# A two-batch attention kernel: the first stores wait for the first stacks, and two stack loads move behind a row move

## The chip, the cores and the metric

The kernel runs on one core of a Trainium2 chip. The metric is the device time in microseconds. Its engines are called PE (TensorE), DVE (VectorE), ACT (ScalarE), POOL (GpSimd) and SP (SyncE, which here only issues transfers).

## The reference

For x of 2 x 1024 x 256 and styles s1, s2 of 2 x 256 each, with 16 heads of 16 columns:

```python
x1 = normalise(x * s1)                      # mean and variance over the 256 columns
q  = heads(x1 @ q_weight.T * q_dc)          # *_dc = rsqrt(sum(weight^2 * style^2) + 1e-8)
k  = heads(x1 @ k_weight.T * k_dc)
v  = x1 @ v_weight.T * v_dc * s2
attn = softmax(q @ k^T * 16 ** -0.5)
out = (attn @ heads(v)) @ w_weight.T * w_dc + v @ u_weight.T * u_dc
return x + out
```

All of it is in float32.

## The kernel before

The 16 heads of each of the 2 batches are taken in 4 groups of 8 heads (128 rows of q or k), and each group in 4 pairs of heads: pairs 0 to 15. A product q k^T of full precision is made in one pass of 48 rows: each of q and k is split into a high and a low piece (`hi`, `lo`), and a **stack** (`qst`, `kst`, four slots, pair p in slot p % 4) interleaves three pieces of each of the 16 columns. The two heads of a pair stand at rows 0 and 64.

Scores are computed twice. In the first pass (`score_chunk`, L916: query blocks against 512 keys, 32 chunks a pair) DVE takes the maximum of every row (L588). When a pair's 32 chunks are done, DVE splits the negated maxima, PE turns them into rows (the **turn**, L889), ACT copies them to `mT` (L733), and SP moves them into rows 48 and 49 of the pair's `qst` (the **row move**, `move_mrow`, L314). In the second pass (`scores`, L896) PE computes the scores with those rows, so that they come out less the maximum; ACT takes exp (L740), and PE weighs the values (L946). The chunks of pair p + 1 run among the second pass of pair p.

How the stacks come about: ACT writes the q or k of a group to `lo` (L710), DVE splits off `hi`, and DVE or POOL subtract. SP stores the pieces to DRAM (`store_pieces`, L296; two transfers for q and two for k, 3,072 KB in all), and loads each pair's stacks back (`load_stacks`, L307; four transfers of 192 KB). ACT may overwrite `lo` for the next group when the stores have landed. Only pair 0's stacks come from SBUF directly (`first_stack`): SP moves those of head 0 (L288), ACT those of head 1 (L676), 12 transfers of 32 KB each. Their arrival is counted for each half of the 1024 columns, 96 for the six transfers of a half:

```python
if p == 0 and quarter == 0:
    pe.wait_ge(first_loaded[Q][half], 96)
    pe.wait_ge(first_loaded[K][kc], 96)
elif r == 0:
    pe.wait_ge(stack_loaded[p % SLOTS], ...)
```

In the opening PE fills units (projections; four banks in turn) between chunks: each step is four chunks and two fills. Steps begin at 28.83 (chunks of block 0) and the step of block 8, the first that needs the second half of q, is at 48.82; block 16, the first of pair 1, is at 62.18. The last three steps have warm-up matmuls (L774) in place of fills. The first scores of the second pass are at 71.32.

SP's order after the opening is a list of events, sorted by a planned step; `turn_step[p]` is the step of pair p's turn, `qk_step(g, m)` that of the last projection of group g. An event only sets the place in SP's queue; what it waits for is in the functions above. The event of a row move is `turn_step[p] + 0.3`. After the first pair of groups, the attention output of a group is multiplied by reciprocals, which SP spreads to `lo` (`spread`, L348) and POOL applies (L482).

Of the kernel before, what the change touches and what calls it, by code (L numbers as in the profile page):

```python
# [16 lines left out]
Q, K, V, W, U = range(5)  # L17
# [16 lines left out]
def cond_attention(nc: bass.Bass, x, cond, wq, wk, wv, ww, wu, out):  # L34
# [7 lines left out]
    PG = HG // 2  # L42
    PAIRS = G * PG
    HEADS = 2 * PAIRS
    C = S // 512
    STEPS = TB
# [22 lines left out]
    with ExitStack() as ctx:  # L69
# [3 lines left out]
        def sem(name):  # L73
            return ctx.enter_context(nc.semaphore(name))
# [61 lines left out]
        first_loaded = [[sem(f"first_loaded{m}{c}") for c in range(C)] for m in range(2)]  # L136
# [35 lines left out]
        turn_step, copy_ahead = {0: -2.0}, {}  # L172
# [44 lines left out]
        def block_step(k):  # L217
            return (k - BLOCKS - LEAD) / 2

        def qk_units(g):  # L220
            return C if g == 0 else 2 * C
# [21 lines left out]
        def qk_step(g, m):  # L243
            return step_of[("qk", g, m, qk_units(g) - 1)]

        def spread_step(g):

            ready = max(STEPS * PG * (g + 1) - (0 if g < G - 1 else STEPS) + 6.0, qk_step(G - 1, K) + 3.0)
            if g == G - 1:
                return ready + 0.9  # L250
            return next(turn + 0.5 + 0.5 * g for turn in sorted(turn_step.values()) if turn + 0.5 >= ready)
# [5 lines left out]
        def _(sp):  # L257
# [25 lines left out]
            def first_stack(hd, m, c, split):  # L283
                stack, pieces = ((qst, Q_PIECES), (kst, K_PIECES))[m]
                col = slice(c * 512, (c + 1) * 512)
                sp.wait_ge(lo_ready, split)
                for i, piece in enumerate(pieces):
                    sp.dma_start(stack[64 * hd + i:64 * hd + HEAD_ROWS:3, 0, col],  # L288
                                 (hi, lo)[piece][hd * D:(hd + 1) * D, m, col]).then_inc(first_loaded[m][c], 16)

            def store_pieces(g, m):
                src, pieces = ((Q_PIECES, K_PIECES)[m]), (hi, lo)
                sp.wait_ge(lo_ready, 4 + split_index(g, m) - 1 if g else 4)
                for piece in (HI, LO):
                    to = [i for i, x in enumerate(src) if x == piece]
                    sp.dma_start(piece_dram[m][g, :, to[0]:to[-1] + 1],  # L296
                                 pieces[piece][:, m:m + 1].to_broadcast([P, len(to), S])).then_inc(stored[g][m], 16)
# [51 lines left out]

            for m, c, split in ((Q, 0, 1), (K, 0, 2), (K, 1, 3), (Q, 1, 4)):  # L350
                first_stack(0, m, c, split)
            for m in (Q, K):
                store_pieces(0, m)

            events = [(turn_step[p] + 0.3, "mrow", p) for p in range(PAIRS)]
            events += [(block_step(0) + 0.1 * p, "stacks", p) for p in range(1, PG)]
            events += [(max(STEPS * (p - 3) + 0.3, qk_step(p // PG, K) + 3.1), "stacks", p) for p in range(PG, PAIRS)]
            events += [(qk_step(g, m) + (3.0 if g > 1 else 6.0), "pieces", (g, m)) for g in range(1, G) for m in (Q, K)]
            events += [(turn_step[4] + 0.4, "x", b) for b in range(B)]
            events += [(STEPS * (p + 1) + 1.5, "output", p) for p in range(PAIRS - 1)]  # L360
            for g in range(G):
                at = STEPS * PG * (g + 1) - (0 if g < G - 1 else STEPS)
                events += [(at + 2.5, "sums", g), (at + 6.0, "reciprocals", g), (spread_step(g), "spread", g)]
# [32 lines left out]
        def _(pool):  # L396
# [97 lines left out]
            events += [(3.3, "roots", 2), (5.3, "roots", 3)]  # L494
            events += [(0.1 * i + (step_of[("wu", i, 0)] + 0.4 if b else 0.2), "scale", (i, b)) for b in range(B) for i in range(2)]
            events += [(spread_step(g) + 4.2, "normalise", g) for g in range(G - 1)]
            events += [(step_of[unit] + 0.9, "add", unit) for unit in rest if unit[0] in ("skip", "att")]
            for _, what, v in sorted(events, key=lambda e: e[0]):
                if what == "low":
                    split_low(*v)  # L500
                if what == "roots":
                    inverse_roots(v)
                    norm_apply(v)
                if what == "scale":
                    scale_weights(*v)
                if what == "normalise":
                    normalise(v)
                if what == "add":
                    add_output(*v)
# [3 lines left out]
        def _(dve):  # L513
# [103 lines left out]
            for _, what, v in sorted(events, key=lambda e: e[0]):  # L617
                if what == "chunk":
                    reduce_chunk(v)
                if what == "split":  # L620
                    split_first(*v)
                if what == "stats":
                    dve.wait_ge(x_styled, (v - TB) // (TB // 2) + 1)
                    tile_stats(v)
                if what == "high":
                    g, m = v
                    taken(dve, "qk", g, m, 2 * C - 1)
                    split_high(m, slice(0, S))
                if what == "reciprocals":
                    reciprocals(v, HG - 2 * (v == G - 1))  # L630
# [23 lines left out]
        def _(act):  # L654
# [30 lines left out]
            def empty(n, unit):  # L685
# [12 lines left out]
                if kind == "qk":  # L698
                    _, g, m, c = unit
                    n_col = S // qk_units(g)  # L700
                    if g < HH:
                        act.wait_ge(dcoef_ready, 1)
                    else:
                        act.wait_ge(dcoef_ready, 2)
                    if g and c == 0:
                        act.wait_ge(stored[g - 1][m], 32)
                    if g == 1 and c == 0:
                        for half in range(C):
                            act.wait_ge(first_loaded[m][half], 96)
                    last = nc.scalar.activation(lo[:, m, c * n_col:(c + 1) * n_col], ps[:, bank, 0:n_col], ACT.Copy,  # L710
                                                scale=dcoef[:, m, g // HH, g % HH:g % HH + 1])
# [355 lines left out]
```

## Time and profile before

| | us |
|---|---|
| median of 3 timed runs (lowest, highest) | 443.19 (441.91, 452.46) |
| the profiled execution's own time | 448.03 |
| its span | 446.2 |
| PE busy | 424.8 (95%) |
| DVE busy | 357.9 (80%) |
| ACT busy | 321.5 (72%) |
| POOL busy | 80.1 (18%) |

The span runs from the first to the last instruction of the profiled execution. Matmuls are pipelined and their ends are modelled, so a busy PE is not a PE at its peak. The granted clock is a share of 2.4 GHz: 1.00 is that level, 0.50 is 1.2 GHz. A transfer's time to landing is counted from the start of its issue.

### The profile page before, as it was taken

The page shows a single profiled execution, that of the slowest core. Times are in us where ns is not written, and L with a number is a line of the kernel's source. Part 1 is how long each engine was busy: PE and PEld are TensorE (multiplying, and loading weights), DVE is VectorE, ACT ScalarE, POOL GpSimd, SP SyncE. Part 2 cuts the span into 40 slices and gives each one's busy share as a digit, 9 for nine tenths or more (in the row PEclk, how much of TensorE's full clock was granted, in tenths as well). Part 3 has the DMA queues.
Part 4 walks back from the last instruction along what each step waited for, and adds up shares of the span by engine and source line. Part 5 has one row for each costly group of instructions (what it writes and reads, how often), then busy time and mean ns, then how long its engine had stood idle before and what let it go on. Part 6 is the DMA issues. An engine that isn't in the chain of part 4 may idle for free.

```text
span 446.2 us, 10950 instructions
## 1 busy us (share of the span) xinstructions
PE 424.8 (95%) x4442; PEld 224.9 (50%) x4442; DVE 357.9 (80%) x632; ACT 321.5 (72%) x648; POOL 80.1 (18%) x73
## 2 busy tenths in 40 slices
PE   5999699999999999999999999989999999998987
PEld 4756365454545445454444454534444444444445
DVE  5656389998989899999898999988898989883024
ACT  2321155588888888888888888867888888878860
POOL 5409046870000002020000020215111113000000
PEclk9996698899999999999999999998999999979999
DMA  8326933330302055245021221384030413000013
GB/s 246 108 47 240 221 60 143 143 73 15 74 15 76 14 192 141 93 147 150 17 62 26 71 92 75 119 180 108 5 83 7 105 33 84 27 13 3 19 48 106
DMA packets 17592, 38.83 MB, mean 87 GB/s; under 512 B 4970, under 2 KB 8298, under 8 KB 17286
## 3 DMA queue, kind: packets, MB, share of 16 engines
q1 hardware_dynamic: 16326, 36.69, 28.6%
q10 hardware_dynamic: 1216, 1.44, 1.4%
q8 instruction: 35, 0.57, 0.6%
q14 instruction: 15, 0.12, 0.1%
HBM read 19.92 MB, written 14.93 MB: 78 GB/s over the span
## 4 chain that ended last, share of the span: by engine, by line
PE 84%; DMA 5%; DVE 5%; ACT 4%; issue 1%; SPq 0%; ACTq 0%
PE ps L946 27%; PE ps L916 19%; PE ps L896 14%; PE ps L810 10%; PE ps L803 5%; DVE mx L588 3%; PE ps L955 3%; ACT prob L740 3%; PE ps L820 2%; DMA Wr<-in_L_cond_q_weight_dram 2%; DMA qst<-lo 2%; PE ps L774 2%; DMA qst<-mT 1%; ACT WUT L720 1%; PE ps L889 1%
## 5 line engine op out<-in xcount | busy, mean ns | idle before, releaser
L588 DVE TENSOR_REDUCE mx<-ps 128x1 f32<-128x512 f32 x512 | 318.2, 681 | 45.7 <-PE ps L916 44.1
L740 ACT ACTIVATE prob<-ps 128x512 f32<-128x512 f32 x512 | 270.4, 604 | 49.7 <-PE ps L896 46.4
L916 PE MATMUL ps<-kst,qst 48*128 48x512 f32 x512 | 168.9, 454 | 5.8 <-DMA qst<-lo 5.0
L896 PE MATMUL ps<-qst,kst 50*128 50x512 f32 x512 | 169.9, 448 | 3.1 <-DMA qst<-mT 2.1
L946 PE MATMUL ps<-prob,vv 128*32 128x256 f32 x2048 | 138.8, 389 | 2.1 <-ACT prob L740 2.1
L916 PEld LDWEIGHTS ps<-kst,qst 48*128 48x128 f32 x512 | 76.9, 192 | 61.9 <-DVE mx L588 32.5
L896 PEld LDWEIGHTS ps<-qst,kst 50*128 50x128 f32 x512 | 78.5, 189 | 38.1 <-ACT prob L740 27.8
L946 PEld LDWEIGHTS ps<-prob,vv 128*32 128x32 f32 x2048 | 54.1, 110 | 66.5 <-issue 37.4
L478 POOL TENSOR_TENSOR lo<-lo,hi 128x1024 f32<-128x1024 f32 x6 | 14.2, 2372 | 183.6 <-DVE hi L552 183.6
L491 POOL TENSOR_TENSOR X<-X,Wsc 128x256 f32<-128x256 f32 x16 | 11.7, 732 | 70.3 <-ACT Wsc L728 70.3
L710 ACT ACTIVATE lo<-ps,dcoef 128x256 f32<-128x256 f32 (+1 forms) x28 | 14.1, 503 | 13.1 <-PE ps L803 9.4
L715 ACT COPY vv<-ps 128x256 f32<-128x256 f32 x16 | 5.9, 373 | 20.7 <-PE ps L803 16.7
L803 PE MATMUL ps<-xT,WT 128*128 128x256 f32 (+1 forms) x48 | 16.4, 483 | 0.9 <-DVE xT L567 0.7
L810 PE MATMUL ps<-xT,WT 128*32 128x256 f32 x256 | 17.1, 385 | 0.0
L774 PE MATMUL ps<-identb 128*128 128x128 bf16 x174 | 13.8, 243 | 1.9 <-POOL identb L403 1.9
L774 PEld LDWEIGHTS ps<-identb 128*128 128x128 bf16 x174 | 12.5, 111 | 2.9 <-POOL identb L403 1.9
L610 DVE RECIPROCAL den<-den 128x64 f32<-128x64 f32 (+1 forms) x4 | 2.1, 518 | 14.6 <-DMA den<-denominators 14.6
L803 PEld LDWEIGHTS ps<-xT,WT 128*128 128x128 f32 x48 | 9.2, 202 | 6.3 <-issue 4.2
L803 PE MATMUL ps<-WT,xT 128*128 128x256 f32 x32 | 11.8, 524 | 0.0
L635 DVE RECIPROCAL hi<-ob 128x512 f32<-128x512 f32 x1 | 3.4, 3352 | 10.3 <-ACT ob L683 10.3
L810 PEld LDWEIGHTS ps<-xT,WT 128*32 128x32 f32 x256 | 6.7, 109 | 8.4 <-ACT lo L710 3.7
L683 ACT COPY ob<-ps 128x512 f32<-128x512 f32 x16 | 9.4, 589 | 1.2 <-PE ps L946 1.2
(76 smaller groups left out, 244.4 us busy)
## 6 DMA issues: line engine op xcount, KB each, us to landing
qst<-q_pieces SPq DMA_DIRECT2D x30, 192.0 KB, 4.1
kst<-k_pieces SPq DMA_DIRECT2D x30, 192.0 KB, 4.3
q_pieces<-hi SPq DMA_DIRECT2D x4, 1024.0 KB, 4.2
k_pieces<-hi SPq DMA_DIRECT2D x4, 1024.0 KB, 4.4
X<-in_x_dram SPq DMA_DIRECT2D x4, 512.0 KB, 8.6
q_pieces<-lo SPq DMA_DIRECT2D x4, 512.0 KB, 4.9
k_pieces<-lo SPq DMA_DIRECT2D x4, 512.0 KB, 5.7
X<-in_x_dram SPq DMA_DIRECT2D x2, 1024.0 KB, 6.1
```

What stands on the lines that cost most here:

```text
L478: nc.gpsimd.tensor_tensor(lo[:, m], lo[:, m], hi[:, m], ALU.subtract).then_inc(lo_ready, 1)
L491: nc.gpsimd.tensor_tensor(X[:, t], X[:, t], yb[:, n % 4], ALU.add).then_inc(y_added, 1)
L588: nc.vector.tensor_reduce(mx[:, p % 2, 2 * r + hd:2 * r + hd + 1], ps[:, q % MAX_BANKS], AX.X, ALU.max).then_inc(chunk_taken, 1)
L710: last = nc.scalar.activation(lo[:, m, c * n_col:(c + 1) * n_col], ps[:, bank, 0:n_col], ACT.Copy, scale=dcoef[:, m, g // HH, g % HH:g % H ...
L740: last = nc.scalar.activation(prob[:, v % 4, c, hd], ps[:, bank], ACT.Exp, scale=SCALE)
L774: nc.tensor.matmul(ps[:, bank, 0:P], identb[:], identb[:], start=True, stop=True)
L803: last = nc.tensor.matmul(ps[:, bank, 0:n_col], left, right, start=(a == 0), stop=(a == len(pairs) - 1))
L810: last = nc.tensor.matmul(ps[row:row + 32, bank, 0:n_col], left[:, row:row + 32], right, start=(a == 0), stop=(a == len(pairs) - 1), tile_ ...
L896: last = nc.tensor.matmul(ps[:, bank], kst[rows(hd, ROWS), p % SLOTS, s * P:(s + 1) * P].bitcast(F32R), qst[rows(hd, ROWS), p % SLOTS, c * ...
L916: nc.tensor.matmul(ps[:, q % MAX_BANKS], qst[rows(hd, HEAD_ROWS), p % SLOTS, qt * P:(qt + 1) * P].bitcast(F32R), kst[rows(hd, HEAD_ROWS), ...
L946: last = nc.tensor.matmul(ps[row:row + VW, PV_BANK, col], vv[:, b * TB + s, 2 * (p % (HH * PG)) + hd], prob[:, v % 4, c, hd, col], start=( ...
L955: last = nc.tensor.matmul(ps[:, LAST_BANKS[i // 2], i % 2 * H:(i % 2 + 1) * H], left, right, start=(first and a == 0 and i % 2 == 0), stop ...
```

## The change

After the transfers of pair 0's stacks and ahead of the stores of group 0, SP waits until the six transfers of q's second half have landed. The loads of pairs 4 to 15 no longer stand at a step of their own where the projections set it, but 0.9 steps behind the first turn that follows. Nothing else is changed; line numbers after the first added function are 3 or 4 higher.

```diff
--- before.py
+++ after.py
@@ -243,6 +243,9 @@
         def qk_step(g, m):
             return step_of[("qk", g, m, qk_units(g) - 1)]
 
+        def behind_turn(step):
+            return next(turn + 0.9 for turn in sorted(turn_step.values()) if turn >= step)
+
         def spread_step(g):
 
             ready = max(STEPS * PG * (g + 1) - (0 if g < G - 1 else STEPS) + 6.0, qk_step(G - 1, K) + 3.0)
@@ -349,12 +352,13 @@
 
             for m, c, split in ((Q, 0, 1), (K, 0, 2), (K, 1, 3), (Q, 1, 4)):
                 first_stack(0, m, c, split)
+            sp.wait_ge(first_loaded[Q][C - 1], 96)
             for m in (Q, K):
                 store_pieces(0, m)
 
             events = [(turn_step[p] + 0.3, "mrow", p) for p in range(PAIRS)]
             events += [(block_step(0) + 0.1 * p, "stacks", p) for p in range(1, PG)]
-            events += [(max(STEPS * (p - 3) + 0.3, qk_step(p // PG, K) + 3.1), "stacks", p) for p in range(PG, PAIRS)]
+            events += [(max(STEPS * (p - 3) + 0.3, behind_turn(qk_step(p // PG, K) + 3.1)), "stacks", p) for p in range(PG, PAIRS)]
             events += [(qk_step(g, m) + (3.0 if g > 1 else 6.0), "pieces", (g, m)) for g in range(1, G) for m in (Q, K)]
             events += [(turn_step[4] + 0.4, "x", b) for b in range(B)]
             events += [(STEPS * (p + 1) + 1.5, "output", p) for p in range(PAIRS - 1)]
```

How this moves instructions on SP's queue. The first place is the opening: the transfers of pair 0 (L288 before), the stores (L296) and pair 1's loads (L307). Before:

```order
L288 DMA qst<-lo 16x512
L296 DMA q_pieces<-hi 128x2x1024 [waits lo_ready]
L296 DMA q_pieces<-lo 128x1024
L296 DMA k_pieces<-hi 128x2x1024 [waits lo_ready]
L296 DMA k_pieces<-lo 128x1024
L307 DMA qst<-q_pieces 48x1024 [waits stored00]
```

and with the change:

```order
L291 DMA qst<-lo 16x512
L299 DMA q_pieces<-hi 128x2x1024 [waits lo_ready,first_loaded01]
L299 DMA q_pieces<-lo 128x1024
L299 DMA k_pieces<-hi 128x2x1024 [waits lo_ready]
L299 DMA k_pieces<-lo 128x1024
L310 DMA qst<-q_pieces 48x1024 [waits stored00]
```

The order is the same; the first store has one wait more.

The second place is behind the stores of group 3's k, ahead of the row move of pair 10 (L314 before, L317 now). The loads are those of pair 12, `lo<-reciprocals` is `spread`. Before:

```order
L296 DMA k_pieces<-lo 128x1024
L307 DMA qst<-q_pieces 48x1024 [waits stored30,bank_filled]
L307 DMA qst<-q_pieces 48x1024
L307 DMA kst<-k_pieces 48x1024 [waits stored31]
L307 DMA kst<-k_pieces 48x1024
L314 DMA qst<-mT 2x8x128 [waits bank_taken]
L314 DMA qst<-mT 2x8x128
L348 DMA lo<-reciprocals 128x1x1024 [waits stored31,stored30,rec_stored]
L348 DMA lo<-reciprocals 128x1x1024 [waits rec_stored]
```

and with the change:

```order
L299 DMA k_pieces<-lo 128x1024
L317 DMA qst<-mT 2x8x128 [waits bank_taken]
L317 DMA qst<-mT 2x8x128
L351 DMA lo<-reciprocals 128x1x1024 [waits stored31,stored30,rec_stored]
L310 DMA qst<-q_pieces 48x1024 [waits stored30,bank_filled]
L310 DMA qst<-q_pieces 48x1024
L310 DMA kst<-k_pieces 48x1024 [waits stored31]
L310 DMA kst<-k_pieces 48x1024
L351 DMA lo<-reciprocals 128x1x1024 [waits rec_stored]
```

The four loads of pair 12 moved behind the row move and behind the first spread. At the same place of group 2 the loads of pair 8 moved behind the row move of pair 6; those of pair 4 and all others kept their places. No other engine's instructions moved.

## Rows read from the trace of the kernel before

**Rows 1.** The page's part 4: the last chain of work, by engine.

```profile
PE 84%; DMA 5%; DVE 5%; ACT 4%; issue 1%; SPq 0%; ACTq 0%
```

**Rows 2.** The chain of waits, opening: start us, us, what.

```profile
40.21 1.33 ACTq L676
...
41.57 7.21 DMA qst<-lo
```

**Rows 3.** The timeline of PE, opening: start, us, operation, [idle before <- releaser].

```profile
41.83 1.99 PE L803 MATMUL ps<-WT,xT 128*128 128x256 f32 x8
48.82 1.29 PE L916 MATMUL ps<-kst,qst 48*128 48x512 f32 x4 [4.99 <-DMA qst<-lo]
...
56.76 0.87 PE L916 MATMUL ps<-kst,qst 48*128 48x512 f32 x4
...
62.18 0.87 PE L916 MATMUL ps<-kst,qst 48*128 48x512 f32 x4
...
71.32 0.50 PE L896 MATMUL ps<-qst,kst 50*128 50x512 f32 x2
```

**Rows 4.** The timeline of SP's queue, opening; the duration is that of issuing.

```profile
37.10 0.58 SPq L296 DMA_DIRECT2D q_pieces<-hi  x1
...
48.48 0.77 SPq L307 DMA_DIRECT2D kst<-k_pieces  x2
...
53.28 0.89 SPq L307 DMA_DIRECT2D kst<-k_pieces  x2
64.78 1.48 SPq L314 DMA_DIRECT2D qst<-mT  x2
```

**Rows 5.** Group of `qst` on SP, 35.0 to 35.8: issue ns, and landing.

```profile
L288 SPq DMA_DIRECT2D qst<-hi x1: 506/506/506, 35.3 to 35.3; - x1
...
DMA to landing us min/median/max: 1.9/1.9/1.9
```

**Rows 6.** Group of `k_pieces`, issued at 39.3: landing, us after issue.

```profile
DMA to landing us min/median/max: 9.2/9.2/9.2
```

**Rows 7.** Group of `kst` on SP, issued at 48.8: landing, us after issue.

```profile
DMA to landing us min/median/max: 4.9/4.9/4.9
```

**Rows 8.** Stretches: length, busy us of PE, PEld, DVE, ACT, POOL; clock, DMA, GB/s.

```profile
42.00:43.00 1.00, 1.00 (x5) 0.89 (x6) 1.00 (x3) 0.00 (x1) 1.00 (x2) 1.00 1.03 410
41.80:47.60 5.80, 2.03 (x10) 1.44 (x8) 2.39 (x4) 1.02 (x3) 3.08 (x2) 1.00 1.01 325
47.70:54.40 6.70, 5.58 (x16) 3.59 (x16) 2.48 (x4) 0.91 (x3) 0.00 (x0) 0.51 0.91 200
68.20:74.90 6.70, 6.59 (x55) 4.16 (x54) 6.33 (x12) 3.06 (x7) 4.30 (x4) 1.00 0.17 65
75.00:81.70 6.70, 6.40 (x31) 2.80 (x29) 6.64 (x17) 3.62 (x8) 5.30 (x5) 0.51 0.66 262
300.40:303.60 3.20, 3.20 (x22) 1.24 (x24) 1.29 (x2) 1.79 (x4) 0.73 (x1) 0.51 0.99 183
```

**Rows 9.** The timeline of SP's queue, row moves (L314) and stack loads (L307).

```profile
226.38 1.35 SPq L314 DMA_DIRECT2D qst<-mT  x2
...
248.63 1.36 SPq L314 DMA_DIRECT2D qst<-mT  x2
...
292.55 0.77 SPq L307 DMA_DIRECT2D kst<-k_pieces  x2
293.46 1.36 SPq L314 DMA_DIRECT2D qst<-mT  x2
...
319.03 1.37 SPq L314 DMA_DIRECT2D qst<-mT  x2
```

**Rows 10.** The timeline of PE at the row move of pair 10.

```profile
296.42 0.96 PE L916 MATMUL ps<-kst,qst 48*128 48x512 f32 x4
298.83 0.46 PE L896 MATMUL ps<-qst,kst 50*128 50x512 f32 x1 [1.45 <-DMA qst<-mT]
```

**Rows 11.** The chain of waits at the row move of pair 15.

```profile
409.51 1.98 DMA qst<-mT
```

## Prediction, made before the change was run

> **What bounds the kernel now.** The chain that ended last comes first: 84% of it is TensorE (PE in the rows) and only 5% is DMA [rows 1]. So a transfer costs time only where PE stands and waits for it, and I looked for those places in PE's waits and in its timeline. Two places touch what the change moves.
>
> In the opening PE stands 4.99 us before the score chunk at 48.82, waiting for the first stack's last piece, `qst<-lo` [rows 3]. The chain says which transfer that is: ScalarE's second issue of the last group of `first_stack` starts at 40.21, its third at 41.57, and the third takes 7.21 us to land, at 48.78 [rows 2]. SP's own transfer of the same kind, issued before any store, took 1.9 us [rows 5]. In between lie the four stores of group 0's pieces (3,072 KB), issued from 37.10 on; the last of them, issued at 39.3, took 9.2 us [rows 4, 6], so it landed at 48.5, together with the late piece. The DMA engines moved 325 GB/s at a share of 1.01 in this stretch [rows 8]: they are full.
>
> Ahead of group 3 (pairs 12 to 15) SP loads the stacks of pair 12 just ahead of the row move of pair 10: the K loads are issued at 292.55, the row move at 293.46 [rows 9]. PE finished the chunks ahead of the first probability scores at 297.38 (296.42 + 0.96) and stood 1.45 us for `qst<-mT` [rows 10]. A late row move elsewhere took 1.98 us to land [rows 11]; this one lands at 298.7, 4.5 us after its second half is issued.
>
> Both stops are followed by a slow stretch: the granted clock was 0.51 (the 1.2 GHz level) from 47.7 to 54.4 and from 300.4 to 303.6 [rows 8].
>
> **Part one, the added wait.** It adds no DMA. SP waits with the stores until all six pieces of Q's second half have landed. Queued behind it on SP: the four stores and then the loads of pairs 1, 2 and 3.
>
> When does it release? ScalarE's third issue no longer meets the stores: an issue before them took 0.51 us [rows 5] instead of the 1.33 of [rows 2], so it starts at about 40.21 + 0.55 = 40.8 and lands 2 us later, 42.8. If the slow issue stays, it is 41.57 + 1.9 = 43.5. I take 43.0. PE reaches this wait at 41.83 + 1.99 = 43.82 [rows 3], so its 4.99 us go, in either case. With them goes the slow stretch: from 48.82 to the chunk at 56.76 are two steps in 7.94 us, and the next two, at full clock, took 62.18 - 56.76 = 5.42, so slowness cost 2.5 us [rows 3]. PE would come to the chunk of 62.18 at 43.82 + 4 x 2.71 = 54.7, 7.5 us early.
>
> What is late next is exactly that chunk: it is the first one of pair 1, and needs pair 1's stacks from the stores. The first store moves from 37.10 to 43.0. The last one landed 48.5 - 37.1 = 11.4 us after the first issue; without ScalarE's 96 KB among them (0.3 us at 325 GB/s) 11.1, so 54.1. The K load can be issued only then; it followed at 48.48, and its second half, issued at 48.8, took 4.9 us [rows 4, 7], so the stacks were complete 5.3 us after the store. That makes 59.4 or 59.5. **PE then waits 54.7 to 59.5, 4.8 us: the stop is moved, not removed.** The bounds: at the 200 GB/s of [rows 8] the 3,072 KB take 15.4 us instead of the 9.5 at 325, and the stacks are there at 65.4; at the best rate there, 410 GB/s, and with no lag, they take 7.5, and the stacks are there at 43.0 + 7.5 + 4.9 = 55.4. I stay at 59.5, because the same bytes go in the same order.
>
> The gain there is 62.18 - 59.5 = 2.7 us if nothing else changes. But a stop of 4.8 us is nearly the old one of 4.99, which was followed by 2.5 us of slowness. I charge it again: 0.2 us remain. By rows 8 a clock fall does not need a stop at all: from 75.0 to 81.7 it was 0.51, after a stretch at 1.00 with PE busy for 6.59 of 6.70 us. The Trainium skill (TensorE: Matmul & The Clock Gate, The HAM clock gate) says that the default state is throttled and activity releases it. By that rule a moved stop brings its slow stretch along and the sum is 0.2; by the row at 75.0, where a busy engine fell too, the fall may also be tied to something else, and the sum is up to 2.7.
>
> Others that wait for the stores: ScalarE may overwrite `lo` for group 1 only when they have landed. Q's, half of the bytes, land at about 48.5; PE fills the first Q unit in the step that begins at 43.82, at about 46.5, and wants its bank again four fills later, near 51. K's land at 54.1; its first unit is filled near 52, and its bank is wanted after 55, when PE stands anyway. The last load is issued 5.6 us later than the 53.28 of today, at 58.9, ahead of the first row move, which came 2.6 us after the chunk of 62.18 and comes at 62.1 or later [rows 3, 4]. These cost nothing; pairs 2 and 3 are used only after 71.32.
>
> **Part two, the moved loads.** Pairs 8 and 12 load behind the row moves of pairs 6 and 10. Four DMAs (768 KB) change places with two of 8 KB each, and at pair 12 also with the first `lo<-reciprocals`; no instruction is added. Pair 4 stays. The row move's release does not move: it waits for ScalarE's copy of the turn, and is issued at 293.46. But Q's 384 KB are no longer among the K store's bytes, so the store lands near 291, and K's 384 KB are no longer ahead. Landing then costs between the 1.98 us of [rows 11] and the 4.5 of today. I take 2 us, since the DMA engines have nothing else then: 294.15 + 2 = 296.2, 1.2 us before PE's 297.38.
>
> What it is worth: row moves follow each other by 248.63 - 226.38 = 22.25 us, but 319.03 - 293.46 = 25.57 here [rows 9]. So **3.3 us**, of which 1.45 are the stop that is credited to the row and the rest the slow stretch and its edges. At pair 8 PE doesn't stop today, so nothing is gained. Cover of the later loads: pair 12's stacks are first read some 2 us ahead of the row move at 319.03, and would land by 307 even at 10 us. The second `lo<-reciprocals` falls behind 768 KB; GpSimd needs it at about 304 and its product only near the end.
>
> **Sum.** Profiled execution 448.03 (span 446.2): -0.2 - 3.3 = 444.5. The median of the three timed runs is 443.19, 4.8 us below it, for reasons that the trace doesn't show; I take the same difference from it: **439.7 us**. About 2%, 8.9 us, is what a measurement of this kernel tells from no change.
>
> **Rivals.**
> 1. *The stop moves, but no slow stretch follows it* (or the one at 75.0, which cost about as much, goes). For: the fall at 75.0 came to a busy engine. Against: the falls at 47.7 and 300.4 both followed stops. 2.7 + 3.3 = 6.0: 437.2 us.
> 2. *The stacks come early.* Stores that meet no other traffic run at the fast bound: the chunk starts at 55.4, PE stops for 0.7 us, no slow stretch follows. 62.18 - 55.4 = 6.8, with 3.3 that is 10.1: 433.1; half way 435. Against: the same bytes in the same order took 11.4 us.
> 3. *The row moves don't gain.* In the timed runs the row may arrive in time already (they are 4.8 us shorter than the profiled one), or it stays late. 0.2 us or nothing: 443 us.
> 4. *Slower: the stores starve pair 1.* If the delayed stores run at the slow bound, the stacks come at 65.4, 3.2 us after the old time of that chunk, with 2.5 us of slowness behind it. Less the 3.3 of part two this is 2.4 us slower: 445.6. It decides from a landing after 63.0 (62.18 + 3.3 - 2.5) on. For it: 5.9 us of delay against a reserve of 8.5 (48.8 + 4.9 to 62.18) that PE's own gain eats up. Against: such a rate is seen only in the loads.
> 5. *The added wait does nothing*, because ScalarE's pieces are slow by themselves. Then its rows before the stores would be slow too. Part two alone: 439.9, within the forecast.
>
> **How the numbers follow.** Forecast 0.46, rival 1 0.21, rival 2 0.09, rival 3 0.14, rival 4 0.07, rival 5 0.03. Predicted 439.7. The range goes from 434.4 (half of rival 2) to 444.0 (all of rival 3); outside it lie rival 4 and part of rival 2, and errors of size. Faster by over 2% means below 434.3: the greater part of rival 2 and a rival 1 in which two slow stretches go, 0.09. Slower by over 2% means above 452: 0.01. Within 2%: 0.90.
>
> **What would show it.** No PE stop before the chunk near 44; SP's first store at about 43; a new PE stop of 4 to 5 us for `kst<-k_pieces` before the first chunk of pair 1, at about 55 to 59.5, and a granted clock near 0.5 behind it; first probability score at about 71. The row move of pair 10 lands 2 us after its issue, PE doesn't wait for it, and the distance to the next is 22.2 us. Wrong would be: no stop at 55 (rival 2), full clock behind it (rival 1), a row move that still takes over 3 us (rival 3), or a first probability score after 74 (rival 4).

## The result, and the profile after

The changed kernel took 441.27 us (median of 20 runs, 436.82 to 445.7) beside 447.87 us of the kernel before (20 runs): a ratio of 0.986, 95% interval 0.9819 to 0.9901. That is within 2%. The forecast was 439.7 us in a range of 434.4 to 444.0, and a gain of 3.5 us; the gain is 6.6 us by these medians. Two of the first three runs of the kernel before (median 443.19) had been low ones.

The executions of one and the same kernel spread over some 10 us. The ratios given with the results leave out an execution that is over 1.5% above the fastest of its kernel, the means below take every one, and where the two disagree the difference lies in the longest executions and settles nothing. The mean is 448.44 us for the kernel before (89 executions, from all series) and 442.21 for the change (26), a difference of -6.2 us, +- 1.3 (95%, from the spread of the executions alone).

The profiled execution of the change has a span of 443.8 us and took 445.6; the one before had 446.2 and 448.03 us, so that this pair differs by only 2.4 us. PE's timeline in the opening:

```profile
32.08 0.73 PE L920 MATMUL ps<-kst,qst 48*128 48x512 f32 x4
...
45.40 0.98 PE L920 MATMUL ps<-kst,qst 48*128 48x512 f32 x4
...
54.33 1.99 PE L807 MATMUL ps<-xT,WT 128*128 128x256 f32 x8
60.44 1.29 PE L920 MATMUL ps<-kst,qst 48*128 48x512 f32 x4 [4.12 <-DMA kst<-k_pieces]
...
72.04 0.50 PE L900 MATMUL ps<-qst,kst 50*128 50x512 f32 x2
```

The stop of 4.99 us at block 8 [rows 3] is gone: block 8's chunks start at 45.40, right behind the fills ahead of them. In its place PE stops 4.12 us ahead of 60.44, the first chunks of pair 1, and what it waits for is now `kst<-k_pieces`. SP's queue there:

```profile
39.71 0.59 SPq L291 DMA_DIRECT2D qst<-lo  x1
44.97 0.38 SPq L299 DMA_DIRECT2D q_pieces<-hi  x1
...
46.95 1.29 SPq L299 DMA_DIRECT2D k_pieces<-lo  x1
...
55.34 0.88 SPq L310 DMA_DIRECT2D kst<-k_pieces  x2
```

The first store waits from the last `qst<-lo` to 44.97. The chain of waits says how long each transfer took (start us, us, what):

```profile
42.32 0.61 ACTq L680
...
42.96 1.99 DMA qst<-lo
...
46.95 8.38 DMA k_pieces<-lo
...
55.69 4.71 DMA kst<-k_pieces
```

ScalarE's third transfer lands in 1.99 us instead of the 7.21 of [rows 2]; its issue ahead costs 0.61 instead of 1.33. The K store takes 8.38 us from issue, the K load behind it 4.71.

The stretches, as in [rows 8] (behind the length comes PE's busy time; the clock is third from the right):

```profile
59.20:65.90 6.70, 5.46 (x26) 3.59 (x27) 2.48 (x4) 0.73 (x2) 1.01 (x2) 0.50 0.98 194
66.00:76.10 10.10, 10.01 (x91) 6.41 (x88) 8.76 (x15) 3.53 (x7) 4.78 (x4) 1.00 0.17 66
76.30:83.00 6.70, 6.39 (x35) 2.74 (x39) 6.64 (x17) 3.63 (x8) 5.19 (x6) 0.50 0.66 260
```

The slow stretch behind the stop moved with it, from 47.7 to 59.2. The one at 75.0 [rows 8] is at 76.3.

At the row move of pair 10, first SP's queue, then PE:

```profile
287.60 0.47 SPq L299 DMA_DIRECT2D k_pieces<-lo  x1
294.31 1.35 SPq L317 DMA_DIRECT2D qst<-mT  x2
295.78 0.66 SPq L351 DMA_DIRECT2D lo<-reciprocals  x1
296.54 2.05 SPq L310 DMA_DIRECT2D qst<-q_pieces  x2
...
316.54 1.38 SPq L317 DMA_DIRECT2D qst<-mT  x2
```

```profile
293.61 0.38 PE L893 MATMUL ps<-identf,mpc 128*32 128x128 f32 x2
...
297.27 0.49 PE L900 MATMUL ps<-qst,kst 50*128 50x512 f32 x1
```

PE has no wait for `qst<-mT` there any more, and the next row move follows at 316.54, 22.23 us later, where it was 25.57 [rows 9].

### The profile page after: what moved, and what is told of

It is laid out like the page before. It is cut to its first block, busy times and chain, and to the rows that moved or that the text cites. A ratio compares the mean times of both kernels' runs of the same rounds, so it can differ in the third digit from the quotient of the medians.

```text
span 443.8 us, 10951 instructions
## 1 busy us (share of the span) xinstructions
PE 425.3 (96%) x4442; PEld 227.5 (51%) x4442; DVE 357.9 (81%) x632; ACT 321.4 (72%) x648; POOL 80.3 (18%) x73
## 4 chain that ended last, share of the span: by engine, by line
PE 83%; DMA 6%; DVE 5%; ACT 4%; issue 1%; SPq 1%; ACTq 0%
PE ps L950 27%; PE ps L920 19%; PE ps L900 15%; PE ps L814 10%; DVE mx L592 3%; PE ps L959 3%; ACT prob L744 3%; PE ps L807 3%; PE ps L778 2%; PE ps L824 2%; DMA k_pieces<-lo 2%; DMA Wr<-in_L_cond_q_weight_dram 2%; DMA kst<-k_pieces 1%; PE ps L784 1%; PE ps L802 1%
## 5 line engine op out<-in xcount | busy, mean ns | idle before, releaser
L482 POOL TENSOR_TENSOR lo<-lo,hi 128x1024 f32<-128x1024 f32 x6 | 14.2, 2373 | 189.1 <-DVE hi L556 189.1
L778 PE MATMUL ps<-identb 128*128 128x128 bf16 x174 | 16.2, 267 | 1.9 <-POOL identb L407 1.9
L778 PEld LDWEIGHTS ps<-identb 128*128 128x128 bf16 x174 | 14.8, 125 | 3.2 <-POOL identb L407 1.9
L461 POOL TENSOR_SCALAR X<-X,mv,rstd 128x256 f32<-128x256 f32 x8 | 9.7, 1225 | 0.2
```

What stands on the lines that cost most here:

```text
L482: nc.gpsimd.tensor_tensor(lo[:, m], lo[:, m], hi[:, m], ALU.subtract).then_inc(lo_ready, 1)
L778: nc.tensor.matmul(ps[:, bank, 0:P], identb[:], identb[:], start=True, stop=True)
```

## Experiments

**1. Only the added wait.**

```diff
-... max(STEPS * (p - 3) + 0.3, behind_turn(qk_step(p // PG, K) + 3.1)), "stacks", p) ...
+... max(STEPS * (p - 3) + 0.3, qk_step(p // PG, K) + 3.1), "stacks", p) ...
```

> The change with the stack loads of pairs 8 and 12 back ahead of the row moves: only the added wait on SP. Theory A (the stop in the opening is moved, not removed, and the row moves are worth 3.3 us by themselves): no stop of PE near block 8, a stop of about 4 us for kst<-k_pieces before the first chunk of pair 1, and the stop of about 1.5 us for qst<-mT at pair 10 is still there; the opening gives 0 to 2.7 us, so 0.5% below the kernel before at most. Rival B (the timed gain of 6.3 us comes mostly from the opening): 4 to 6 us below the kernel before.

444.84 us (median of 12), ratio 0.9985 (0.994 to 1.0031). PE's waits in the opening and at pair 10:

```profile
32.45 0.73 PE L920 MATMUL ps<-kst,qst 48*128 48x512 f32 x4
...
59.96 1.29 PE L920 MATMUL ps<-kst,qst 48*128 48x512 f32 x4 [3.17 <-DMA kst<-k_pieces]
...
71.96 0.50 PE L900 MATMUL ps<-qst,kst 50*128 50x512 f32 x2
```

```profile
299.46 0.47 PE L900 MATMUL ps<-qst,kst 50*128 50x512 f32 x1 [1.04 <-DMA qst<-mT]
```

Both stops are where theory A puts them: 3.17 us for pair 1's K stack, and 1.04 for the row of pair 10. By this ratio the wait is worth 0.7 us, in an interval that holds nothing as well as 2 us; experiment 5 shows how far a single series can be trusted, and experiment 9 repeats this one.

**2. Only the moved loads.**

```diff
-            sp.wait_ge(first_loaded[Q][C - 1], 96)
```

> The change without the added wait: only the loads of pairs 8 and 12 behind the row moves. Theory A: the 5 us stop at block 8 is there as before, the distance from the row move of pair 10 to the next falls from 25.6 to 22.2 us, and the time is 3.3 us (0.7%) below the kernel before. Rival B: less than 2 us below it. Rival C (the row move of pair 10 is late only because of how the profiled execution ran): no difference in the timed runs.

442.47 us (6 runs), ratio 0.9868 (0.9791 to 0.9946). The stop at block 8 is there (4.92 us), the one at pair 10 is gone:

```profile
44.68 1.29 PE L919 MATMUL ps<-kst,qst 48*128 48x512 f32 x4 [4.92 <-DMA qst<-lo]
```

```profile
288.55 1.36 SPq L317 DMA_DIRECT2D qst<-mT  x2
...
310.81 1.38 SPq L317 DMA_DIRECT2D qst<-mT  x2
```

The distance of the row moves is 22.26 us, as expected. The ratio gives a gain of 5.9 us in an interval from 2.4 to 9.4, so the expected 3.3 are neither shown nor refuted by this series; experiment 10 repeats it.

**3. Pair 1's K stacks from SBUF.** Six transfers of 64 KB, issued by SP where it would only wait.

```diff
+            for hd in range(2):
+                row = (2 + hd) * D
+                for i, piece in enumerate(K_PIECES):
+                    sp.dma_start(kst[64 * hd + i:64 * hd + HEAD_ROWS:3, 1, :],
+                                 (hi, lo)[piece][row:row + D, K, :]).then_inc(second_loaded, 16)
             sp.wait_ge(first_loaded[Q][C - 1], 96)
...
-                for m in (Q, K):
+                for m in (Q, K) if p != 1 else (Q,):
```

PE and ScalarE wait for `second_loaded` where they need it, and the counts of slot 1's stacks are 32 lower.

> The change, and the K stacks of pair 1 are made like those of pair 0, by six transfers of 64 KB from hi and lo, issued by SP in the time in which it waits; only the Q stacks of pair 1 still go through DRAM. Theory A (PE stands for the K store and the K load behind it, 8.4 + 4.7 us): the stop before the first chunk of pair 1 falls from 4.1 us to under 1, and with it goes the slow stretch of 6.8 us at 0.50, which costs 2.5 us; the time is 4 to 6.5 us below the change. Rival D (the DMA engines are full, so whatever is loaded comes as late): PE stands as long as in the change, now for the Q stacks, and the time is that of the change within 1 us.

439.16 us (6 runs), ratio 0.9823 (0.9756 to 0.9889). PE's stop ahead of pair 1 is 1.20 us instead of 4.12, and there is no slow stretch between 42.0 and 72.4:

```profile
31.97 0.73 PE L931 MATMUL ps<-kst,qst 48*128 48x512 f32 x4
...
58.02 0.82 PE L931 MATMUL ps<-kst,qst 48*128 48x512 f32 x4 [1.20 <-issue]
...
67.12 0.50 PE L908 MATMUL ps<-qst,kst 50*128 50x512 f32 x2
```

```profile
42.00:58.00 16.00, 14.42 (x64) 9.61 (x64) 13.31 (x22) 7.35 (x28) 6.83 (x5) 1.00 0.91 272
58.00:72.40 14.40, 14.18 (x120) 9.20 (x120) 13.61 (x23) 5.60 (x13) 10.10 (x10) 1.00 0.58 163
```

For these 1.20 us the profile names no releaser ("issue"). The times say what they were: pair 1's second Q load is issued at 52.7 and lands 5.2 us later, at 57.9, and the chunk starts at 58.02:

```profile
L311 SPq DMA_DIRECT2D qst<-q_pieces x1: 1164/1164/1164, 52.7 to 52.7; - x1
...
DMA to landing us min/median/max: 5.2/5.2/5.2
```

From block 0's chunks to the first probability score it is 35.15 us, where the change has 39.96. So most of the second stop was the trip of K through DRAM, and what is left of it is, by these times, the trip of Q. Rival D falls: the six direct transfers got through, and the Q stacks came early enough for a stop of 1.2 us, not 4.1. Of the 4.8 us in the profile 3.1 (+- 2.2) are in the means; expected were 4 to 6.5.

**4. The moved stop filled with warm-up matmuls.**

```diff
             for k in range(0, BLOCKS + LEAD, 2):
+                if k == BLOCKS:
+                    pe.wait_ge(chunk_taken, 2 * k - MAX_BANKS + 1)
+                    warm_up(60, 0)
```

> The change, with 60 warm-up matmuls (3.6 us at full clock) in the moved stop, ahead of the first chunk of pair 1. Theory E (a stop costs itself and a slow stretch behind it): the stop stays the same in length but is filled, the granted clock stays 1.00 up to 75 us, and the first probability score comes 1 to 2 us earlier; the time is 1 to 2 us below the change. Rival F (the fall of the clock is not tied to the stop): the clock falls all the same, and the warm-up matmuls cost nothing or up to 1 us.

440.24 us (6 runs), ratio 0.9862 (0.9802 to 0.9922). The filler took the stop's place:

```profile
51.20 3.51 PE L778 MATMUL ps<-identb 128*128 128x128 bf16 x60
54.84 0.80 PE L920 MATMUL ps<-kst,qst 48*128 48x512 f32 x4
...
63.91 0.50 PE L900 MATMUL ps<-qst,kst 50*128 50x512 f32 x2
```

```profile
28.00:66.00 38.00, 37.45 (x268) 26.25 (x267) 32.53 (x54) 11.82 (x39) 18.54 (x14) 1.00 0.57 157
```

The granted clock is 1.00 from 28 to 66: with the stop filled, no slow stretch came behind it. It did not stay there up to 75 us, as expected: the next slow stretch begins at 67.3 us, 3.4 us behind the first score, where the change's begins at 76.3, 4.3 us behind it. The distance from block 0 (28.26) to the first score is 35.65 us. Not all that it is shorter than the change's 39.96 belongs to the filler, for the change's profile has a further slow stretch from 38.8 to 42.2, and this one has none there. The mean is 2.0 us (+- 2.0) below the change's.

**5. The kernel before against itself.**

> The kernel before, unchanged, timed against itself: it shows what a difference of nothing looks like, and gives a second profile. Theory G (the moves are worth 3.3 us in the profile and near 5.5 in the timed runs, because the stop at the row move of pair 10 is longer or is followed by a longer slow stretch in other executions): the stop for qst<-mT at pair 10 is there again, and the distance to the next row move lies anywhere from 23.7 (no slow stretch) to 27 us. Rival H (the 5.5 us are scatter): ratio 1 with an interval as wide as that of the two moved loads alone, and the distance again about 25.5 us.

447.1 us (6 runs) beside 450.26, ratio 0.9894 with an interval from 0.9835 to 0.9953. The kernels are identical, so the interval of one series does not cover what changes from series to series, and 1% from a single series is no finding. By the means, too, it is 3.1 us (+- 3.0) below the 17 executions of the same kernel that were timed beside it. The profile tells more:

```profile
44.70 1.29 PE L916 MATMUL ps<-kst,qst 48*128 48x512 f32 x4 [4.95 <-DMA qst<-lo]
```

```profile
295.00 0.47 PE L896 MATMUL ps<-qst,kst 50*128 50x512 f32 x1 [1.09 <-DMA qst<-mT]
```

The stops are there again, 4.95 and 1.09 us, but the row moves are 23.80 us apart, and no slow stretch follows the second stop.

**6. The change again.**

> The changed kernel again, beside the kernel before on the same chip: 0.986 of it if the first result holds, 0.992 if the 3.3 us of the profile are all. The distance from the row move of pair 10 to the next is 22.2 us in either case, and the distance from block 0's chunks to the first probability score is 38 to 40.5 us, as the clock falls.

444.68 us (6 runs) beside 450.26, ratio 0.9739 (0.9658 to 0.9819). It was timed beside the same executions of the kernel before as experiment 5, which may make this gain look too large as it did there; with this series the mean of the change is 442.21. In the profile the stop ahead of pair 1 is 3.59 us, the distance from block 0 to the first score 39.69, and that of the row moves 22.25.

**7. Only pair 12's loads moved.**

```diff
-... for p in range(PG, PAIRS)]
+... for p in range(PG, PAIRS) if p != 3 * PG]
+events += [(next(turn + 0.9 for turn in sorted(turn_step.values()) if turn >= qk_step(G - 1, K) + 3.1), "stacks", 3 * PG)]
```

> The kernel before with only the loads of pair 12 behind the row move of pair 10; those of pair 8 stay where they were. By the prediction the move of pair 8 is worth nothing, since PE doesn't stop there: the time is that of both moves without the added wait, 0.987 to 0.993 of the kernel before. If pair 8's move is worth something in the timed runs (rival), it is 1 to 2 us above that.

446.59 us (12 runs), ratio 0.9929 (0.9878 to 0.9981); mean 445.69, 2.8 us (+- 1.7) below the kernel before. Both moves together are 3.7 (+- 1.6) below it (experiment 10), so pair 8's is worth nothing that can be told. Pair 8's K load stands 1.73 us ahead of the row move of pair 6 in this kernel, and PE doesn't stop:

```profile
203.79 0.77 SPq L307 DMA_DIRECT2D kst<-k_pieces  x2
205.52 1.36 SPq L314 DMA_DIRECT2D qst<-mT  x2
```

**8. The K stacks of pair 1 from SBUF, and 20 warm-up matmuls** in what is left of the stop. The edit of experiment 3, and that of experiment 4 as

```diff
+                    warm_up(20, 0)
```

> The change with pair 1's K stacks from SBUF and 20 warm-up matmuls (1.2 us) in what is left of the stop before pair 1's first chunk. If the leftover stop of 1.2 us brings no slow stretch, the same as without the warm-up matmuls, 0.982 of the kernel before; if it does, 1 to 2 us less. In either case the least of all kernels so far.

440.56 us (6 runs), ratio 0.9753 (0.9696 to 0.981). The mean, 439.4, is that of experiment 3 (439.1): the warm-up matmuls add nothing that can be told. Behind them PE still stands for 0.52 us, until 52.44; pair 1's second Q load, issued at 46.8, lands at 52.4.

**9. Only the added wait, again.**

> Only the added wait, a second time, because one series of runs of an unchanged kernel came out at 0.989 of itself, so that a single series does not settle 2 us. Theory I (the wait is worth 2 to 2.5 us on average): the mean of both series is 2 us or more below the mean of all runs of the kernel before (448.45). The forecast's 0.2 us: both series together within 1 us of it. In the profile the stop for kst<-k_pieces at pair 1 is 3 to 4 us, and the stop of about 1 us at the row move of pair 10 is there.

446.42 us (12 runs), ratio 0.9979 (0.993 to 1.0028). By the ratios of the two series the wait is worth 0.7 and 0.9 us. By the means it is 2.2 us (+- 1.2): 446.22 us over both (24 runs). The two measures differ, and the size of the gain stays open between nothing and some 3 us. In the profile the stop ahead of pair 1 is 4.43 us. The row of pair 10 was later than in any other profile:

```profile
299.86 0.46 PE L900 MATMUL ps<-qst,kst 50*128 50x512 f32 x1 [1.69 <-DMA qst<-mT]
```

```profile
293.59 0.77 SPq L310 DMA_DIRECT2D kst<-k_pieces  x2
294.41 1.36 SPq L317 DMA_DIRECT2D qst<-mT  x2
```

```profile
301.60:308.20 6.60, 6.60 (x44) 2.65 (x44) 3.17 (x5) 3.20 (x7) 4.07 (x4) 0.51 0.65 171
```

The next row move came 27.21 us later.

**10. Only the moved loads, again.**

> Only the two moved loads, a second time. The forecast's 3.3 us: mean of both series near 445.1. If the moves carry all of the gain of 6.2 us: near 442.2. The stop of 5 us at block 8 is there, none at pair 10, and the distance of the row moves is 22.2 us.

445.74 us (12 runs), ratio 0.9942 (0.989 to 0.9995). Both series: mean 444.73 us (18 runs), 3.7 us (+- 1.6) below the kernel before. The forecast's 3.3 lie inside, the 6.2 of the whole change don't. The row moves are 22.20 us apart, the stop at block 8 is 5.95 us.

**11. The kernel before, with its stop at block 8 filled.**

```diff
+                if k == BLOCKS // 2:
+                    pe.wait_ge(chunk_taken, 2 * k - MAX_BANKS + 1)
+                    warm_up(70, 0)
```

> The kernel before with 70 warm-up matmuls (4 us at full clock) in its stop of 5 us ahead of block 8's chunks. Theory E (the slow stretch of 6.8 us behind the stop is brought by it): the stop is filled, the granted clock stays 1.00 behind it, the distance from block 0's chunks to the first probability score falls by 2 to 2.5 us from 39.1 (where no slow stretch lies before the stop) or 42.5 (where one does); the time is 2 to 2.5 us below the kernel before. Rival F (the fall comes with or without the stop): the distance stays, and the time is that of the kernel before.

445.59 us (12 runs), ratio 0.9928 (0.9868 to 0.9989). The filler was too short for what it was to show:

```profile
42.15 4.07 PE L774 MATMUL ps<-identb 128*128 128x128 bf16 x70
49.49 1.29 PE L916 MATMUL ps<-kst,qst 48*128 48x512 f32 x4 [3.27 <-DMA qst<-lo]
```

The transfer came late, at 49.4, and after 4.07 us of filler PE still stood for 3.27; the clock was 0.52 behind it. So this neither shows nor refutes that a filled stop keeps the clock, and its gain in the means, 2.9 us (+- 1.9), is not explained by what the profile shows of the opening (42.99 us from block 0 to the first score). Something else is of use: PE did not wait for the row of pair 10, in the unchanged order.

```profile
292.48 0.77 SPq L307 DMA_DIRECT2D kst<-k_pieces  x2
294.06 1.36 SPq L314 DMA_DIRECT2D qst<-mT  x2
...
316.44 1.37 SPq L314 DMA_DIRECT2D qst<-mT  x2
```

**12. Experiment 8 again.**

> The fastest kernel so far a second time (pair 1's K stacks from SBUF, 20 warm-up matmuls): 439 to 440 us on average, 2.5 us below the change's 442.2. If the first series was luck, 442.

441.27 us (6 runs), ratio 0.981 (0.9727 to 0.9894). Experiments 8 and 12 together have a mean of 439.89 us (12 runs), 8.6 us (+- 1.7) below the kernel before and 2.3 (+- 1.9) below the change; with experiment 3, which is nearly the same kernel, it is 439.63 (18 runs) and 2.6 (+- 1.7). By the means this version beats both kernels, if the change by little; the ratios (0.9823, 0.9753 and 0.981 beside the change's 0.986 and 0.9739) don't tell it from the change. The stop ahead of pair 1 that is left behind the 20 matmuls is 1.69 us here, and again the Q load explains it: issued at 52.2, it takes 7.9 us, and the chunk starts at 60.26.

## Why the prediction was right, and where it was not

**The added wait removes the stop at block 8: right.** ScalarE's last transfer lands in 1.99 us (forecast 2), its issue is fast again, and PE no longer stops there. The first store is at 44.97, where the forecast had 43.0; but this profile's block 0 began 3.25 us later than before, and counted from block 0 the store came 12.9 us behind it, forecast 14.2.

**The stop is moved, not removed: right, and somewhat too long.** Forecast 4.8 us; 4.12 and 3.59 in the profiles of the change, 3.17 and 4.43 in those of the wait alone. The term that was too large is the trip of K: 16.4 us from the first store to the complete stack in the forecast, 60.40 - 44.97 = 15.4 in the profile.

**The slow stretch comes along: right, as far as the profiles tell.** All nine profiles in which PE stopped for over 3 us, unfilled, at either place have 6.8 us at about 0.50 that begin in the stop. The four in which the stop was filled or the stacks came in time, experiments 3, 4, 8 and 12, have none there. But a stop is not all that a fall goes with. From the change's profile:

```profile
32.00:38.80 6.80, 6.59 (x31) 4.25 (x31) 6.16 (x11) 1.70 (x5) 1.49 (x2) 1.00 0.14 30
38.80:42.20 3.40, 3.40 (x10) 2.51 (x9) 2.57 (x5) 0.64 (x2) 3.40 (x3) 0.50 0.13 29
```

PE was busy for 6.59 of the 6.80 us ahead of this fall. Ten of the fourteen profiles have such a slow stretch, which begins between 33.6 and 39.4 us, and all have one that begins between 66 and 78 us, none with a stop of that size ahead of it; their cause stays open. The Trainium skill (TensorE: Matmul & The Clock Gate, The HAM clock gate) says that the clock is throttled by default and that activity releases it. The nine stops and the filled one of experiment 4 agree with that; what brought the falls behind a busy PE is not shown by any run.

**The opening is worth 0.2 us: perhaps too little, not settled.** The gain as a whole is 6.2 us (+- 1.3) for a forecast of 3.5, so the sum missed something, and this term is the likeliest: by the means the wait is worth 2.2 us (+- 1.2). But by the ratios it is 0.7 and 0.9 us, with intervals that hold 0.2 as well as 2.2, and an unchanged kernel came out 3.1 us below itself in one series (experiment 5). The stops speak for some gain: 5.36 us on average in the five profiles without the wait and filler (4.99, 4.95, 4.92, 5.95, 5.99), 3.83 in the four with it, 1.5 us less. The prediction had set a new stop that was too long against a single old one that was among the shorter. The profiles as a whole don't show it: the first score comes at 72.0 to 72.1 us in the four with the wait, at 71.3 to 71.6 in three of the five without and at 66.82 and 66.85 in the other two. Counted from block 0, it is 39.5 to 40.0 us in those with it, 42.5 to 43.1 in the three and 39.07 and 39.08 in the two. What parts the three from the two is a slow stretch near 34 us, ahead of everything that the change touches, and those with the wait have a shorter one from about 39.

**The row move of pair 10 gains 3.3 us: right.** Both moves together give 3.7 (+- 1.6) by the means, pair 12's alone 2.8 (+- 1.7), and in all nine profiles in which pair 12's loads are moved the distance is 22.2 to 22.3 us. The size that the prediction took from one profile varies, and it goes with how far ahead of the row move the K load is issued. Five profiles have the old order:

| profile | K load ahead of row move, us | stop for the row, us | distance of row moves, us |
|---|---|---|---|
| experiment 9 | 0.82 | 1.69 | 27.21 |
| before | 0.91 | 1.45 | 25.57 |
| experiment 1 | 1.04 | 1.04 | 23.73 |
| experiment 5 | 1.09 | 1.09 | 23.80 |
| experiment 11 | 1.58 | none | 22.38 |

The row's second half landed 4.59, 4.50, 4.09 and 4.14 us after its issue in the first four. My reading is that the less ahead the K load is, the more of it is still under way when the row's 8 KB are queued behind it; no run moved the K load alone. The stops of 1.69 and 1.45 us had a slow stretch behind them, those of 1.04 and 1.09 none. The mean of the last column is 24.5, 2.3 above the new distance; that the timed gain is nearer to 3.7 is inside the interval.

**Pair 8's move is worth nothing: right**, as far as a difference of 1.0 us (+- 2.2) tells. In the six profiles that have its old order its K load is issued 1.36 to 1.89 us ahead of the row move of pair 6, PE does not stop for that row, and the next row move follows 22.2 to 22.3 us later.

**The offset of 4.8 us between the profiled execution and the median: wrong.** 443.19 was the median of three; over 89 executions the mean is 448.44, next to the profiled 448.03. The base was 4.7 us too low (443.19 for 447.87) and the gain 3.1 us too small (3.5 for 6.6 by the medians), and these partly cancel: that 439.7 is only 1.6 us from the measured 441.27 is in part luck. On the base of 448.4 the same sum would have given 444.9.

**The parts add up by the means.** -2.2 (wait) and -3.7 (moves) make -5.9; the whole change has -6.2. With the wait at the 0.7 to 0.9 us of the ratios they make 4.5, and the rest would be open. Of the rivals, the second and fourth didn't come: the stacks came neither early nor late. The third is refuted by experiments 2, 7 and 10, though in one of the five profiles of the old order, experiment 11's, the row did come in time. The fifth is refuted by the profiles of the change and of experiments 1, 4, 6 and 9, in which the piece lands in 1.98 or 1.99 us. The first gives the right total (6.0 us) for a wrong reason: the slow stretch did follow the moved stop.

## What to carry to other kernels

A wait that clears the road for one transfer puts everything that it holds back on the path of the next reader; work out that reader's time with PE's own gain subtracted, and look for a way round (here a few direct transfers in the idle time of the queue) before counting the gain. A small transfer that PE waits for should not be queued closely behind a large one that nobody needs for 20 us: here 8 KB took 4.1 to 4.6 us when they were queued about 1 us behind 384 KB. Where identical kernels differ by 1% between series, one profile of before and three runs fix neither the base nor the size of a stop: take a second profile of the kernel before first. And a wait whose releaser the profile calls "issue" can still be one for a transfer: compare its end with the landings.

## What the runs showed of the hardware

Executions differ in the opening ahead of anything that was changed. Block 0's chunks start between 27.67 and 29.00 us in eight profiles and between 31.97 and 32.59 in six. In the late ones PE was slow earlier on: in the change's profile its 16 matmuls of L784, ahead of the first projections, took 3.52 us from 13.40 on, and 1.90 in experiment 4. All six late starts are of kernels with the added wait (of eight such), none of the six without it. Nothing in the change acts so early, and the profiles are one execution each; whether it is chance was not settled.

Slow stretches of the clock came at three places in the opening: 3.4 or 6.8 us from 33.6 to 39.4 on, 6.8 us in every unfilled stop of over 3 us, and 3.4 or 6.8 us from 66 to 78 on. Only the second goes with a stop of PE, and it moved when the stop moved. It came in experiment 11, too, where 4.07 us of the stop were filled and 3.27 left open.

A transfer of 32 KB from ScalarE's queue took 7.2 to 8.7 us to land when the stores of 3,072 KB had been issued on SP's queue ahead of it (six profiles), and 1.98 or 1.99 us when they waited for it (five).
